# An expert's second down product over 128 rows instead of 64, in a four-layer kernel

**Profiler page.** The page is one execution under the profiler, slowest core; times in us unless marked ns, Lnnn a source line. Parts: engine busy times, 40 slices in busy tenths (PEclk is TensorE's granted clock), DMA queues, the critical chain, the costliest instruction groups (busy, mean ns, idle before and its releaser), DMA issues. The chain is left out here.

```text
span 1709.1 us, 18666 instructions
## 1 busy us (share of the span) xinstructions
PE 1515.8 (89%) x5792; PEld 1025.0 (60%) x5792; DVE 1050.0 (61%) x1535; ACT 587.9 (34%) x1050; POOL 786.0 (46%) x483
## 2 busy tenths in 40 slices
PE   6999966899957999989999989999994799999992
PEld 3344323577745777777787878888873455555551
DVE  4887679797789887889888865552453122222220
ACT  4434633343544344544334332121320122222220
POOL 3467854253744355644445434773277222222222
PEclk9999988999978999999999999999997899999996
DMA  6899764256654667657455557998770699999976
GB/s 206 253 283 265 212 200 165 77 158 188 207 178 126 202 205 219 204 184 270 151 187 180 182 168 253 372 376 255 249 244 26 203 353 361 349 359 348 355 203 123
DMA packets 186370, 388.77 MB, mean 227 GB/s; under 512 B 19970, under 2 KB 94082, under 8 KB 177584
## 3 DMA queue, kind: packets, MB, share of 16 engines
q1 hardware_dynamic: 158192, 331.28, 58.5%
q0 software_dynamic: 20032, 39.92, 9.9%
q10 hardware_dynamic: 8064, 16.55, 2.7%
HBM read 310.04 MB, written 124.35 MB: 254 GB/s over the span
## 5 line engine op out<-in xcount | busy, mean ns | idle before, releaser
L1517 POOL TENSOR_TENSOR y<-y,hc 128x2048 f32<-128x2048 f32 x64 | 293.2, 4581 | 248.8 <-DVE hc L1349 248.8
L597 PE MATMUL bank<-tokT,ring 128*128 128x512 f32 x768 | 309.8, 403 | 12.8 <-DVE xall L1201 6.8
L1331 DVE TENSOR_TENSOR_SCAN bx<-bank,state,bx 128x512 f32<-128x512 f32 x256 | 312.7, 1267 | 0.8
L599 PE MATMUL bank<-tokT,ring 128*128 128x512 f32 x768 | 304.0, 396 | 0.0
L598 PE MATMUL bank<-tokT,ring 128*128 128x512 f32 x768 | 303.4, 395 | 0.0
L974 ACT ACTIVATE bank<-dl,an 128x512 f32<-128x512 f32 x256 | 171.0, 684 | 326.7 <-DVE bx L1331 326.7
L1523 POOL TENSOR_TENSOR act<-th,act 128x512 fp32r<-128x512 f32 x88 | 116.0, 1318 | 259.9 <-ACT act L898 259.8
L853 PE MATMUL bank<-wset,xeT 128*128 128x384 f32 x512 | 177.8, 491 | 0.0
L597 PEld LDWEIGHTS bank<-tokT,ring 128*128 128x128 f32 x768 | 147.2, 192 | 49.1 <-issue 17.0
L599 PEld LDWEIGHTS bank<-tokT,ring 128*128 128x128 f32 x768 | 146.5, 191 | 32.3
L598 PEld LDWEIGHTS bank<-tokT,ring 128*128 128x128 f32 x768 | 147.1, 192 | 29.9
(11 more groups left out here) (155 smaller groups left out, 2126.3 us busy)
## 6 DMA issues: line engine op xcount, KB each, us to landing
ring<-w_all SPq DMA_DIRECT2D x286, 512.0 KB, 4.0
wset<-wset_in SPq DMA_DIRECT2D x64, 1280.0 KB, 7.9
slots<-empty_in SPq DMA_DIRECT2D x16, 1154.0 KB, 8.4
w_all<-staged_u SPq DMA_DIRECT2D x64, 256.0 KB, 3.2
xe<-slots ACTq DMA_DIRECT2D x56, 288.5 KB, 7.3
w_all<-fst SPq DMA_DIRECT2D x48, 256.0 KB, 3.7
w_all<-staged_d SPq DMA_DIRECT2D x32, 256.0 KB, 3.9
xall<-x_in SPq DMA_DIRECT2D x4, 1024.0 KB, 10.0
```

Source lines behind the costliest of these rows:

```text
L597: nc.tensor.matmul(b[:, :], w[:, k, 0, :], x[:, 0, k, :], start=(k == 0), stop=False)
L599: last = nc.tensor.matmul(b[:, :], w[:, k, 1, :], x[:, 0, k, :], start=False, stop=(k == KT - 1))
L1331: nc.vector.tensor_tensor_scan(bx[:, k, :], dA[k % 2][:, :], bx[:, k, :], state[:, k, n:n + 1], ALU.mult, ALU.add).then_inc(S_sc, 1)
L1517: nc.gpsimd.tensor_tensor(y[c % 2][:, :, :], y[c % 2][:, :, :], hc[:, :, :], ALU.add).then_inc(S_ya, 1)
```

**Timings so far.**

| | before |
|---|---|
| median of 3 runs | 1715.03 us (1714.16 to 1725.11) |
| profiled execution, its own time | 1710.87 us |
| its span | 1709.1 us |
| TensorE busy | 1515.8 us (89%) |
| granted TensorE clock, mean | 0.947 |
| VectorE / GpSimd / ScalarE busy | 61% / 46% / 34% |
| first and last `rows_T` matmul (L844) | 1334.2 and 1665.3 us |
| matmuls of the two down products (L869, L870) | 65.5 us and 71.9 us, 128 each |

**Reference program.**

```python
# E=64 experts, K=8 per token, H=512, I=192, CAP=128 rows per expert
h = jax.nn.silu(jnp.einsum('ech,ehi->eci', inp, wg)) * jnp.einsum('ech,ehi->eci', inp, wu)
out = jnp.einsum('eci,eih->ech', h, wd)
```

**Change tried.** The slice of the weights for the second down product takes all 128 partitions, zeros included. `he` grows from 192 to 256 columns per buffer; its last 64 columns are set to zero once, at the start of the expert stage on VectorE, after the first `xe` transfer has landed. The second transpose has 128 columns of `he`, not 64, and fills all 128 partitions of its half of `hT`; the second down product contracts 128 rows.

```diff
-                        wde[i] = wset[i][:, WGU:WGU + D], wset[i][0:FR, WGU + D:WGU + 2 * D]
+                        wde[i] = wset[i][:, WGU:WGU + D], wset[i][:, WGU + D:WGU + 2 * D]
...
-                he = sb(expert_rows, "he", [P, 2, FE])
+                he = sb(expert_rows, "he", [P, 2, 2 * P])
...
                         nc.tensor.transpose(CHT[i % 2][:, 0:P], he[:, i % 2, 0:P], ident[:, :])
-                        last = nc.tensor.transpose(CHT[i % 2][0:FR, P:2 * P], he[:, i % 2, P:FE], ident[:, :])
+                        last = nc.tensor.transpose(CHT[i % 2][:, P:2 * P], he[:, i % 2, P:2 * P], ident[:, :])
...
                         nc.tensor.matmul(CO[i % 2][:, :], hT[:, i % 2, 0, :], wde[i][0], start=True, stop=False)
-                        last = nc.tensor.matmul(CO[i % 2][:, :], hT[0:FR, i % 2, 1, :], wde[i][1], start=False, stop=True)
+                        last = nc.tensor.matmul(CO[i % 2][:, :], hT[:, i % 2, 1, :], wde[i][1], start=False, stop=True)
...
-                        nc.vector.tensor_tensor(he[:, i % 2, :], te[:, i % 2, :], CG[i % 2][:, FE:2 * FE], ALU.mult).then_inc(S_h, 1)
+                        nc.vector.tensor_tensor(he[:, i % 2, 0:FE], te[:, i % 2, :], CG[i % 2][:, FE:2 * FE], ALU.mult).then_inc(S_h, 1)
...
+                    dve.wait_ge(S_xe[0], 16)
+                    nc.vector.memset(he[:, :, FE:2 * P], 0.0)
                     steps(dve, step)
```

**Forecast.** TensorE was taken to bound the expert stage; 0.29 us saved per expert, 64 times, gives 18.6 us, with lag absorbed apart from a few us at the end: 1696.5 us forecast, range 1693 to 1707 us.

**Effect.** About level: a run takes 0.47% less time than it did.

The kernel after takes 1709.78 us in the median of 8 runs (1703.08 to 1714.00), the kernel before 1715.84 us in the median of 8 (1714.16 to 1725.11). The ratio is 0.9953, with a 95% interval of 0.9932 to 0.9975. In a later comparison on another occasion the same two kernels came to 1706.11 and 1718.83 us, ratio 0.9924 (0.9906 to 0.9943). So the change makes the kernel 0.5% to 0.8% faster, where 1.1% had been forecast.

A forecast was written before the change was run, and what follows sets the result against it.

The forecast's parts named there:

- a product of 64 rows between products of 128 keeps two weight loads from hiding behind matmuls: Expert stage, TensorE: loads entering and leaving the 64-row product wait until the array empties; with 128 rows both can hide.
- Its size: Expert stage, two down products: 0.95 + 1.06 - 2 x 0.86 = 0.29 us saved per expert, 64 times, 18.6 us.
- eight buffers absorb any lag of the transfers, but for a few us at the end: Expert stage: eight buffers for weights, rows and outputs absorb any transfer lag, apart from a few us at the end.
- the 1.04 share of the transfers: Expert stage: the transfer share read from the profile before, 1.04 with 351 GB/s.
- a step of 5.0 us asks more of transfers that are nearly full: Expert stage: a 5.0 us step per expert asks more of transfers already at share 1.04 with 351 GB/s.
- the granted clock might fall with a fuller array: Expert stage: clock 0.97, nothing hidden, adds about 10 us, to 1725 us; chance of slower by over 1% 0.03.

**Why the prediction missed.**

Forecast was 1696.5 us, in a range of 1693 to 1707, by a gain of 18.6 us in the stage of the 64 experts. Measured were 1709.78 us against 1715.84, a gain of 6.1 us, and on a second occasion 1706.11 us against 1718.83, a gain of 12.7 us. The main cause: TensorE became as fast as forecast and a little faster, one expert in 4.96 us in place of 5.30, but the adds by which GpSimd scatters each expert's rows to DRAM could not follow, one in 5.62 us, and from about 1560 us on they held TensorE up.

**That a product of 64 rows between products of 128 keeps two weight loads from hiding behind matmuls: right.** The distances around the second down product showed 0.95 and 1.06 us where 0.86 was enough. With 128 rows they became 0.85 and 0.86 us; with the product alone put back to 64 rows, all else left as changed, they were 0.95 and 1.06 us again and the kernel took 0.9999 times the time of before. The wider transpose, which that run kept, gained nothing by itself. The Trainium skill, "TensorEngine Tiling (Array Packing)", section "Key Properties", says that a change of the tiling mode drains TensorE. If a product of 64 rows counts as such a change, the trace of before agrees: the load of that product and the load behind it start only with their matmuls, after 0.76 us idle each. A load of 64 columns (L862, the second transpose) shows no such wait: it starts 0.11 us ahead of its matmul, as the load of 128 columns does in the kernel after.

**Its size: somewhat small.** Forecast was 0.29 us per expert. Measured is 5.30 - 4.96 = 0.34 us; the term left out is 0.05 us in the row transposes behind the 64-row product (0.49 us, now 0.44). Where nothing holds up TensorE this is 21.8 us: the expert stage, from the first row transpose (L844) to the start of the last second down product (L870), took 342.8 us before and 321.0 us with the change and half of each expert's rows left out of GpSimd's adds.

**That eight buffers absorb any lag of the transfers, but for a few us at the end: wrong. This is the step that failed, and the main cause of the missing gain.** A lag is absorbed only while it stays under the depth of the buffers, and this one grows with every expert until the buffers are used up. GpSimd adds each expert's rows into one of two accumulators in DRAM and waits for the add before it on the same accumulator, so at most two are in flight. Beside the weight loads of the faster stage an add takes 10.3 us and one starts every 5.62 us, against TensorE's 4.96: 0.66 us more lag with each expert. The 31st expert's slot for scale, row numbers and output was held for 40.7 us, until 1539.8 us; eight slots at 4.96 us are 39.7 us deep. From there on VectorE waited for adds (64.6 us in all), and TensorE for VectorE. The stage came out at 327.9 and 330.3 us in two traces in place of 321.0. The adds also ended later: the last one started 5.0 and 4.3 us after the start of the last L870, where it had been 2.6 us, and the rest behind the stage took 34.1 and 33.6 us, where it had been 32.1. Of 21.8 us this leaves 13 and 11.

Two runs show that it is the adds, and the second that it is their number in flight. With half of each expert's rows left out of the adds the stage took 321.0 us and the kernel 0.9877 times the time of before. With four accumulators, so up to four adds in flight, and the bytes per expert unchanged, the stage took 321.3 us and the kernel 0.9879 times the time of before (the two further accumulators are not summed up, so that half of the experts are missing from its result). A single add was slower there, about 15.5 us, so the gain is that more of them overlap. Halving the adds without the change gave 1.0006: before, there was nothing to be had from them.

The trace of before could have told. There the adds had fallen behind early in the stage, as the first and the last of twelve rows of GpSimd show (start us, us, what it waited for in brackets):

```profile
1370.67 1.54 POOL L1651 DMA_INDIRECT out<-ye,tok  x1 [4.74 <-DMA out<-ye,tok]
...
1428.49 1.54 POOL L1651 DMA_INDIRECT acc<-ye,tok  x1 [3.27 <-DMA acc<-ye,tok]
```

While behind they followed each other in 57.8 us for eleven, 5.26 us each, hardly faster than the step of 5.30. They had next to no room, and a step of 5.0 us had to outrun them. The prediction read the 1.04 share of the transfers as a load that could be deferred, and did not ask which queue lacked the depth.

**That a step of 5.0 us asks more of transfers that are nearly full: right, but that alone was not the limit.** They moved 368 GB/s (1400 to 1500 us) in the changed kernel and 362 with four adds in flight, where VectorE waited 0.2 us for adds and no matmul waited for weights. What differed was who lagged: an expert's weights landed in 11.3 us in the one and in 16.2 us in the other (medians of 1400 to 1600 us), where their lag grew through the stage to 18.6 us and stayed within the 39.7 us of eight buffers. For the weights, then, the forecast of the buffers held; for the adds it did not. The Trainium skill, "DMA: Bandwidth & Descriptors", section "Issuing engines are not separate DMA queues", says that transfers issued by different engines run on the same DMA engines and interleave. The traces agree: once the weight loads are over, the adds follow at 3.0 us each in the kernel after (eight from 1648.63 to 1672.42 us) instead of 5.62:

```profile
1648.63 1.56 POOL L1653 DMA_INDIRECT out<-ye,tok  x1 [2.28 <-DMA out<-ye,tok]
...
1672.42 1.54 POOL L1653 DMA_INDIRECT out<-ye,tok  x1 [1.66 <-DMA out<-ye,tok]
```

**That the granted clock might fall with a fuller array: it did not.** It was 1.00, its higher level of 2.4 GHz, from 1360 to 1660 us in the traces of before and after.

**The rest of the time.** From the start of the expert stage to the end of the kernel the two traces of the changed kernel gain 13 and 11 us on the trace of before. On the second occasion the times say the same: the changed kernel gained 12.7 us, with halved adds 20.7 us (20.1 in its trace), with four adds in flight 20.1 us (21.4). Only the first comparison, with 6.1 us, lacks 5 to 7 us. If those executions were like the trace taken with them, the lack lies ahead of the expert stage; no run shows its cause. The stage began at 1334.2, 1342.1, 1338.1 and 1352.2 us in the four traces with the 64-row product and at 1347.9, 1340.8, 1346.3 and 1343.4 us in the four with 128 rows. The ranges overlap, though without the one execution that began at 1352.2 us, a long one of 1727.98 us, they hardly would; that the change delays the earlier stages by a few us is neither shown nor excluded. The memset that it adds starts at 1347.99 us in the trace, after TensorE's first transpose of the stage at 1347.95, and delays nothing before it.

**What to carry to other kernels.**

Look for matmuls of fewer rows between full ones: if the weight load ahead of them or behind them does not start before its matmul does, padding with zeros that are already there can cost nothing and save the exposed loads. Before you count a saving in a step that many engines share, read each queue's own pace in a stretch in which it was behind: a queue that needs 5.26 us per item has no room for a step of 4.96 us, however idle its engine looks. Buffers absorb a lag only while its total stays under their depth; compare the lag per item, times the items, with that depth, for each queue by itself. And when transfers are full, the number in flight can decide which queue falls behind: four adds in flight in place of two moved the lag to the weights, which had the room.

**What was not expected of the hardware.**

The pace of the adds depends on what runs beside them: with two in flight one started every 5.26 us while behind in the kernel before, every 5.62 us in the kernel after with its faster weight loads, and every 3.0 us with no weight loads beside it. Two more adds in flight did not move more bytes (362 against 368 GB/s) and made a single add slower (about 15.5 us against 10.3), yet the adds kept up, and the weights landed later instead. And the part of the kernel ahead of the expert stage varied by 18 us between two traces of the same kernel (the stage began at 1334.2 and 1352.2 us), more than the change gained.
